# Token halves at the joints of a four-layer transformer kernel, a longer lag in the grouped experts, and one weight load issued earlier

## The edit

- Attentions 2 and 3 are here `attention(1)` and `attention(3)`. Both now start when the first half of their queries is there; the second half's columns and queries are made inside the loop at tile 0, and for `attention(1)` the second half of the values at tile 1.
- The end of `ffn2` goes by halves: the hidden projections, the second matmul and both norms (`after_ff`, `after_layer`). The multiplication by `ln2_g` and the additions are fused in other pairs than before.
- `norm` and the norm after the one-headed attention scale half 0 before they take the statistics of half 1.
- In the grouped experts the lag between projection and gating goes from 2 chunks to 4, with six hidden buffers for four, and `hidden(1)` moves into the ranking of the gates.
- The four clearings of the rotation buffers go from VectorE to ScalarE.
- The third head pair's weights are issued before the second pair's turned rows and six gate spreads of the first pair.

The diff, cut to its core:

```diff
@@ -75,7 +75,7 @@
...
-L1_LAG = 2
+L1_LAG = 4
 TIE = 1e-37
...
@@ -351,6 +357,7 @@
 
         SG = [QT[:, :], KT[:, :]]
         HID = [KX[i // 2][:, i % 2, :, :].rearrange("p h k -> p (h k)") for i in range(4)]
+        HID1 = HID + [PB[:, 0, :], PB[:, 1, :]]
         X_hi, X_lo = PT_r[0][:, :], PT_r[1][:, :]
         w_l1_lo = stage_r[:, L1_AT:L1_AT + L1W].rearrange("p (m c n) -> p m c n", m=3, c=9)
         w_l1_hi = [big_r[:, 2 * m:2 * m + 2, :].rearrange("p a n -> p (a n)")[:, 0:9 * 128]
...
@@ -556,11 +563,13 @@
             sp.wait_ge(outputs_kept, 16)
             spread_outputs(0, 0)
             spread_outputs(0, 1)
+            wait_full(sp, "y.0.7")
+            load_qkv(2)
             turn_rows(1)
             for e in range(2, E0):
                 spread_outputs(0, e)
             for hp in range(HP - 1):
-                if hp + 2 < HP:
+                if 1 <= hp < HP - 2:
                     wait_full(sp, f"y.{hp}.7")
                     load_qkv(hp + 2)
                 if hp >= 1:
...
@@ -767,6 +778,10 @@
                         act.wait_ge(ld_l1 if i == 1 else ld_l3, 16)
                     if upper_parts and 3 <= t < 3 + len(upper_parts):
                         upper(*upper_parts[t - 3])
+                    if t == 0 and i == 1:
+                        columns(2, halves=(1,))
+                    if t == 0 and i == 3:
+                        last_queries(1)
                     if t < T:
                         wait_read(act, f"s{i}.{t}")
                         act.activation(PB[:, t % 3, :], PB[:, t % 3, :], ACT.Exp, scale=8.0 ** -0.5)\
...
@@ -787,6 +802,13 @@
                         act.activation(OT[u % 2], OT_acc[u % 2], ACT.Copy).then_inc(ot_read, 1)
                     if i != 0 and t == 7:
                         out_columns(i, 0)
+
+            def last_queries(p):
+
+                columns(7, halves=(p,))
+                wait_full(act, f"q3.{p}", 1)
+                act.activation(half(QT, p), slot(f"q3.{p}")[:, 0:512], ACT.Identity, bias=col("bq3"))\
+                    .then_inc(read(f"q3.{p}"), 1)
 
             def out_columns(i, p):
 
...
@@ -844,8 +866,15 @@
                     wait_full(act, f"G.{c}", p + 1)
                     act.activation(half(SG[c % 2], p), half(slot(f"G.{c}"), p), ACT.Silu)\
                         .then_inc(read(f"G.{c}"), 1)
-                if c == L1_LAG:
+                if c == L1_LAG - 1:
                     gate_columns("gt1", GT[:, :])
+
+            wait_full(act, "U.8")
+            for rot in ROT:
+                for j in range(2):
+                    r = slice(64 * j + 32, 64 * j + 64)
+                    act.activation(rot[r, :].rearrange("p (a n) -> p a n", a=T), over(ident[r, :], T), ACT.Copy,
+                                   scale=0.0).then_inc(rot_cleared, 1)
 
             columns(4)
             split_qkv(0)
...
@@ -981,12 +1009,17 @@
 
             def norm(l, src, add=None):
 
-                for p in range(2):
-                    if add is not None:
-                        settle(add(p))
-                    stats_of(l, src, p)
-                for p in range(2):
-                    scale(l, src, p)
+                if add is not None:
+                    settle(add(0))
+                stats_of(l, src, 0)
+                if add is not None:
+                    settle(add(1))
+                    scale(l, src, 0)
+                    stats_of(l, src, 1)
+                else:
+                    stats_of(l, src, 1)
+                    scale(l, src, 0)
+                scale(l, src, 1)
                 scaled(l)
 
             def rows_of(x, p):
...
+                                         in1=over(const("sin1"), 8), op0=ALU.add, op1=ALU.mult).then_inc(read(name), 1)
+                wait_read(dve, name, reads)
                 dve.tensor_tensor(half(out, p), half(out, p), half(turned, p), ALU.add).then_inc(done, 1)
+
+            def second_queries(p):
+
+                one, two = f"q1a.{p}", f"q1b.{p}"
+                wait_full(dve, one, 1)
+                rope1_cos(one, col("bq1"), QT, p, slot(one)[:, 0:512])
+                wait_read(dve, one)
+                wait_full(dve, two, 1)
+                rope1_sin(two, col("bq1p"), QT, XAT, p, q_ready, slot(two)[:, 0:512])
 
             def add_out(i, p):
 
...
@@ -1170,15 +1217,11 @@
             add_next(1)
             values(1, row("bv1"), 1, [0])
             scale(3, X, 1)
-            values(1, row("bv1"), 1, [1])
             scaled(3)
-
-            for p in range(2):
-                rope1_cos("qa", col("bq1"), QT, p)
-                wait_read(dve, "qa", p + 1)
-                rope1_sin("qb", col("bq1p"), QT, PB[:, 0, :], p, q_ready)
+            second_queries(0)
             attention_and_norm(1, 1, 4, [(w_l1_lo[:, m], w_l1[:, m], w_l1_hi[m], FF_PARTS["w1"] + m + 1)
-                                         for m in range(2)], lambda p: lower_x("x1", X_lo, XT[1], X_hi, p))
+                                         for m in range(2)], lambda p: lower_x("x1", X_lo, XT[1], X_hi, p),
+                               {0: lambda: second_queries(1), 1: lambda: values(1, row("bv1"), 1, [1])})
 
             wait_read(dve, "rt")
             s4 = SC[:, :, :].rearrange("p t (g e) -> p (t g) e", g=4)
...
@@ -1226,6 +1269,7 @@
             for t in range(T):
                 ins = dve.match_replace(gates[:, t, :], best4[:, t, :], masked[:, t, :], -9.0)
             settle(ins)
+            hidden(1)
             settle(dve.scalar_tensor_tensor(out=gates, in0=gates, scalar=-5.0, in1=SC[:, :, :],
                                             op0=ALU.is_lt, op1=ALU.mult))
             settle(dve.tensor_reduce(wsum, gates, AX.X, ALU.add))
@@ -1233,13 +1277,9 @@
             settle(dve.reciprocal(wsum, wsum))
             settle(dve.tensor_tensor(gates, gates, over(wsum, 16, 2), ALU.mult))
             three_parts(gates, lambda i: G3[:, :, 16 * i:16 * i + 16], 16, rest)
-            for c in range(1, 9 + L1_LAG):
+            for c in range(2, 9 + L1_LAG):
                 if c < 9:
                     hidden(c)
-                if c == 8:
-                    for rot in ROT:
-                        for j in range(2):
-                            dve.memset(rot[64 * j + 32:64 * j + 64, :], 0.0).then_inc(rot_cleared, 1)
                 if L1_LAG <= c < 8 + L1_LAG:
                     gated(c - L1_LAG)
 
...
@@ -1261,10 +1301,10 @@
                 if t % 4 == 3:
                     ins.then_inc(read("o2"), 1)
                     wait_read(dve, "o2", t // 4 + 1)
+                    if t == 7:
+                        scale(6, X, 0)
                     stats_of(6, X, t // 4)
-
-            for p in range(2):
-                scale(6, X, p)
+            scale(6, X, 1)
             scaled(6)
             for p in range(2):
                 lower_x("x2", X2_lo, XT[1], X2_hi, p)
...
@@ -1378,20 +1418,32 @@
             values(3, row("bv3"), 0)
             dve.wait_ge(y1_ready, 1)
             add_ff = add_acc(XN[0], "ff", 1)
-            for p in range(2):
+            def after_ff(p):
+
                 settle(add_ff(p))
                 stats_of(8, XN[0], p)
-
-            for p in range(2):
-                scale(8, XN[0], p)
+                for t in range(4 * p, 4 * p + 4):
+                    ins = dve.scalar_tensor_tensor(out=XN[1][:, t, :], in0=XN[0][:, t, :], scalar=meanvar[:, t, 0:1],
+                                                   in1=row("ln2_g"), op0=ALU.subtract, op1=ALU.mult)
+                settle(ins)
+
+            def after_layer(p):
+
+                dve.wait_ge(ln_rstd[p], 9)
+                dve.wait_ge(x_added, 2)
+                for t in range(4 * p, 4 * p + 4):
+                    ins = dve.scalar_tensor_tensor(out=X[:, t, :], in0=XN[1][:, t, :], scalar=rstd[:, t:t + 1],
+                                                   in1=X[:, t, :], op0=ALU.mult, op1=ALU.add)
+                ins.then_inc(xn_ready[p], 1)
                 scaled(8, [p])
-                settle(dve.tensor_tensor(rows_of(XN[1], p), rows_of(XN[1], p), over(row("ln2_g"), 4), ALU.mult))
-                dve.wait_ge(x_added, 2)
-                settle(dve.tensor_tensor(rows_of(X, p), rows_of(X, p), rows_of(XN[1], p), ALU.add))
                 stats_of(9, X, p)
 
-            for p in range(2):
-                scale(9, X, p)
+            after_ff(0)
+            after_layer(0)
+            after_ff(1)
+            scale(9, X, 0)
+            after_layer(1)
+            scale(9, X, 1)
             scaled(9)
             attention_and_norm(3, 3, 10, (), lambda p: lower_x("x3", X_lo, XT[0], X_hi, p))
 
...
@@ -1529,6 +1581,8 @@
                                                 start=mask is None, stop=True, skip_group_check=True)
                                 if bb == 1:
                                     done(ins, name)
+                    if t in then:
+                        then[t]()
                     if 1 <= t <= T:
```

(126 more changed lines are left out.)

## The computation

```python
x = x + attention0(norm(x), ctx)                    # 16 heads, causal
x = x + ffn0(norm(x))                               # experts by position, gelu
x = x + attention1(norm(x), ctx)                    # 16 heads, rotary, projections
x = x + ffn1(norm(x))                               # 16 routed experts, top 4, and a shared one
x = x + attention2(norm(x), ctx)                    # one head of 128
x = x + ffn2(norm(x))                               # below
x = x + attention3(ctx, norm(x), mask)              # 16 heads, projections
x = x + ffn3(norm(x))                               # 16 experts, top 32 tokens each

# ffn2: 16 heads of 64, 8 value and 8 output experts per head, 2 chosen by sigmoid gates
q, k = rope(x @ Wq), rope(x @ Wk)
v = sum_e gate_v[e] * (x @ Wv[e])
o = softmax(q k^T / 8) v
s = ln(x + sum_e (gate_o[e] * o) @ Wo[e]) * ln1_g + ln1_b
out = ln(s + relu(s @ W1 + b1) @ W2 + b2) * ln2_g + ln2_b
```

## Where the time went without the edit

| what | value |
|---|---|
| median of three runs | 722.45 us |
| the profiled execution's own time | 721.96 us |
| its span | 720.1 us |
| TensorE busy | 596.9 us (83%) |
| VectorE busy | 493.5 us (69%) |
| GpSimd busy | 317.9 us (44%) |
| ScalarE busy | 225.5 us (31%) |
| mean granted TensorE clock | 0.931 |

### One profiled run, no edit

How to read it: one execution, slowest core, us unless ns; L and a number is a source line. 1 busy time by engine, 2 the same in 40 slices (tenths; PEclk the granted TensorE clock), 3 DMA queues, 4 the chain that set the end, 5 groups by cost and what they waited for, 6 DMA issues and landing times. The chain is left out here.

```text
span 720.1 us, 12767 instructions
## 1 busy us (share of the span) xinstructions
PE 596.9 (83%) x5205; PEld 475.4 (66%) x5205; DVE 493.5 (69%) x821; ACT 225.5 (31%) x409; POOL 317.9 (44%) x286
## 2 busy tenths in 40 slices
PE   3696777778945988979999999999897388688996
PEld 1255744566844576868898888888894334466886
DVE  3787387766466748668797977888662747576665
ACT  0265416542203442121221304040203047354440
POOL 6332134100014369659796969687506248100000
PEclk9899998969987899989999999999999789889998
DMA  9900060000000106958595959587712000008301
GB/s 274 307 2 2 1 230 1 2 1 1 1 0 0 21 11 156 246 119 210 130 249 108 257 115 238 122 208 167 185 65 113 0 1 1 1 4 310 128 32 29
DMA packets 25993, 72.89 MB, mean 101 GB/s; under 512 B 5632, under 2 KB 11504, under 8 KB 25328
## 3 DMA queue, kind: packets, MB, share of 16 engines
q1 hardware_dynamic: 23248, 65.24, 34.7%
q10 hardware_dynamic: 2688, 6.84, 3.1%
HBM read 66.76 MB, written 1.11 MB: 94 GB/s over the span
## 5 line engine op out<-in xcount | busy, mean ns | idle before, releaser
L1609 PEld LDWEIGHTS psum<-stage,big 128*128 128x128 f32 x1280 | 153.7, 193 | 8.4 <-DVE big L1452 2.2
L1609 PE MATMUL psum<-stage,big 128*128 128x128 f32 x1280 | 156.2, 277 | 3.2 <-DVE big L1452 1.8
L609 POOL TENSOR_TENSOR rstd<-vareps,minus_half 128x4 f32<-128x4 f32 x22 | 22.8, 1038 | 186.9 <-DVE vareps L967 186.9
L682 POOL TENSOR_TENSOR big<-big 128x512 f32<-128x512 f32 x43 | 55.1, 1282 | 9.5 <-DVE big L1311 9.4
L1311 DVE TENSOR_TENSOR big<-psum,big 128x1024 f32<-128x1024 f32 x43 | 52.4, 1220 | 7.4 <-PE psum L1486 4.0
L1484 PE MATMUL psum<-KX_r,ctxR_sb_r 128*128 128x512 f32 x128 | 55.3, 432 | 0.0
L1486 PE MATMUL psum<-KX_r,PT_r 128*128 128x512 f32 x128 | 50.8, 397 | 0.0
L1485 PE MATMUL psum<-stage_r,PT_r 128*128 128x512 f32 x128 | 50.5, 395 | 0.0
L833 ACT ACTIVATE KX_r<-stage 128x1280 fp32r<-128x1280 f32 x8 | 10.2, 1270 | 127.8 <-DMA stage<-in_w_l 127.8
L1539 PEld LDWEIGHTS psum<-consts_sb,PB 128*128 128x128 f32 x192 | 23.1, 153 | 39.5 <-ACT PB L772 34.5
L1021 DVE TENSOR_REDUCE mx<-psum 128x16 f32<-128x1024 f32 x24 | 29.3, 1222 | 24.0 <-PE psum L1527 23.9
(11 more groups left out here) (265 smaller groups left out, 1383.0 us busy)
## 6 DMA issues: line engine op xcount, KB each, us to landing
stage<-in_w_l SPq DMA_DIRECT2D x16, 512.0 KB, 7.3
gate_ring<-kept_outputs SPq DMA_DIRECT2D x32, 256.0 KB, 8.5
VX<-kept_outputs SPq DMA_DIRECT2D x32, 256.0 KB, 4.6
stage<-in_w_l ACTq DMA_DIRECT2D x1, 4224.0 KB, 30.8
OC<-kept_outputs SPq DMA_DIRECT2D x16, 256.0 KB, 10.0
XT<-kept_outputs SPq DMA_DIRECT2D x16, 256.0 KB, 8.8
small<-kept_outputs SPq DMA_DIRECT2D x16, 256.0 KB, 8.1
PB<-kept_outputs SPq DMA_DIRECT2D x16, 256.0 KB, 6.3
```

The costliest lines, as they stand in the source:

```text
L682: settle(pool.tensor_tensor(yb[:, :, 0:4, :], yb[:, :, 0:4, :], yb[:, :, 4:8, :], ALU.add))
L1609: ins = pe.matmul(ACC[:, 128 * t:128 * t + 128], x[:, 128 * t:128 * t + 128], w, start=first and t % 4 == 0, stop=True, skip_group_check=True)
```

## A guess before measuring

TensorE was taken as busy throughout except in four stretches where it waits, all touched by the change. Terms 5 + 5 + 6 + 2.5 - 4 = 14.5 us, of which 12.5 kept: 710 us, range 703 to 718.

## On the chip

Faster: a run takes 2.7% less time than it did.

The kernel after takes 703.08 us, the median of four runs (702.55 to 705.1), against 722.98 us before, now the median of four runs as well; the ratio is 0.9733, with a 95% interval of 0.9707 to 0.9759. That is 19.9 us less. The prediction had 710 us, 703 to 718. Two executions far above the rest of their kernel's, 874.1 us of the kernel with the load put back and 3161.76 us of the kernel before, were in a slow state; the ratios leave both out, and so does the median given for the first.

The account below looks back on a forecast made before the run.

Parts of the forecast that it names:

- The step that failed: Grouped experts of layer 2: a lag of 4 removes TensorE's 4.7 us gate-product wait and shorter ones before it, gaining 5 us.
- The early weights: Head-pair loop's second pair: issuing the third pair's weights first removes TensorE's 6.0 us wait, gaining 5 us.
- a risk beside it: Loop's first pair: late turned rows and spreads stall as much as gained, norms and attention starts eat the rest: 724 us.
- The norms by halves: Three norms: scaling half 0 before half 1's statistics uncovers GpSimd's second power, about 1.04 us plus a wait; 4 us lost.
- `ffn2`'s end and the last attention: Layer 3's end: normalized rows come earlier by halves, 5 us, plus 1 us from the feed-forward by halves.
- The second attention: Attention 2 starts without the second half of values and queries, which VectorE still does in its loop: 2.5 us gained.

## Afterwards

### Why the time came out below the forecast, inside its range

**The main cause: VectorE's clearings, which the prediction gave no share in the gain.** The stretch of the grouped experts, up to the next norm's first columns, gave 10.84 us of the 19.9 us, more than half, and the largest share of that is the move of four clearings from VectorE to ScalarE. With this move alone the kernel before went from 722.88 to 715.72 us, and this stretch shrank by 6.12 us. With the longer lag alone it went to 718.51 us, the stretch shrank by 2.65 us, and TensorE's wait stayed at 4.67 us.

The step that failed: the prediction took TensorE's 4.7 us wait for VectorE's gate product as the price of a short lag, credited the lag of 4 with removing it and the shorter waits before it, and forecast 5 us in all for this stretch. The gate product was named only because it came last. What held it up was on its own engine: four clearings 1.18 us apart, in program order ahead of it. The lag left that wait as it was. So the 4.67 us were in the sum, but for a wrong reason, and the term was 5.8 us too small. The wait had also cost clock: in the trace before the granted clock averages 0.57 over 204 to 208 us, behind the idle time, and the last three accumulations took 7.06 us instead of 5.52 us. So the clearings were worth 4.67 + 1.54 = 6.2 us. The lag's own share is what went of the waits of 1.84 and 1.11 us at the first gate columns, of which 0.39 us stayed: 2.6 us, for which the forecast had left 0.3 us. Another 0.84 us is half 0 of the norm behind, which now comes earlier. And 0.89 us is in VectorE's wait for TensorE's first projection, 0.91 us for 1.80 us: the granted clock was back at 1.00 about 6.9 us after this stretch's start in the trace after and 9.2 us after it in the trace before. That time varied between 6.3 and 9.6 us over the profiles, so this part may be from run to run. These make 10.5 of the 10.84 us.

**The early weights: right, and about as large as forecast.** Forecast 5 us, because ScalarE was stuck in order at the split of weights behind six gate spreads. With only the load put back where it was, TensorE's wait for the divided probabilities returned at 7.5 us, and the time was 709.40 us against 703.08, 4.8 us more by the ratios and 6.3 us by the medians. The prediction named a risk beside it, that turned rows and spreads come late and stall the loop as much again. It was real and smaller: 3.5 us of waiting for the rotated keys in the profile after and 1.9 us in a second profile of the same kernel. With the load behind the turned rows it was 0.90 us, with no change in time that can be measured (702.43 against 703.07 us).

**The norms by halves: right, a loss.** Forecast a loss of 4 us, from GpSimd's power (the reciprocal square root of a norm) uncovered and half 1 late while TensorE needs both halves. With the old order in three norms (behind the grouped experts, behind the one-headed attention and in the middle of `ffn2`) the kernel after took 699.34 us instead of 703.08. In the traces half 1's columns start 1.56, 1.11 and 1.57 us later against the work that feeds them, 4.2 us in all. Half 0 comes 0.84 us earlier behind the grouped experts, and little runs on it alone. In the stretch from there to the first pair's turned probabilities, 4.14 us longer in the trace after, these are 2.40 us (1.56 + 0.84) and 1.11 us; 0.6 us of it is not isolated.

**`ffn2`'s end and the last attention: direction right, size somewhat too large.** Forecast 6 us, with the loss of the norm in the middle of `ffn2` counted among the norms. TensorE's wait at this joint fell from 11.4 to 7.1 us, and from VectorE's first addition to the first transposed rows took 10.54 us instead of 14.87. Little of this is the newly fused operations, which took VectorE 2.27 us for one half, where the old ones took 2.49 us; the rest is the order by halves. The whole stretch gained 3.76 us in the pair of traces, and 2.5 to 3.8 us against the trace before in all four profiles with the new norms. With the 1.57 us that went to the norm in the middle of `ffn2` added back, that is 4.1 to 5.3 us. No run changed this part alone. The queries of half 1 now stand between the first two scores: in the last attention VectorE waits 1.85 us for the second one, so part of the earlier start is given back, as was forecast.

**The second attention: almost nothing.** Forecast 2.5 us. From its first columns to the last columns behind it TensorE took 58.74 us in the trace before and 57.53 us after. Over all profiles it is 57.55 to 58.74 us without this part of the change and 56.73 to 58.48 us with it. The term was mis-sized: the second half's columns, queries and rotation now stand behind the first scores, and VectorE still idles 1.29 and 1.02 us for them. That work was moved behind the first tile and stayed on the path. This reading is from the traces; the part was not tried alone.

**The sum.** The forecast total was 14.5 us, cut to 12.5 us for caution, and 19.9 us came. Besides the cut, the term of the grouped experts was 5.8 us too small, and the start and the end of the kernel, priced at nothing, gave 3.5 us in the pair of traces, of which 0.8 us is the new wait of GpSimd told below and most of the rest is from run to run. Two terms missed the other way: the second attention by 1.3 us in that pair, and `ffn2`'s end by 0.7 us in it and up to 1.9 us in others. The time of 703.08 us lies at the very edge of the range, and that it is inside is luck: it needed these misses to offset part of the other.

### What to carry to other kernels

When a wait names a small instruction, read what its engine did in the time before it: here housekeeping in program order ahead of it was the cause, and a deeper pipeline only moved the wait. A load behind which an in-order engine blocks should be issued by what that block delays, not by when its own data is used. Splitting a norm in halves can pay only if something runs on half 0 alone; in three norms here it uncovered a latency that the other half's statistics had covered.

### What the runs showed of the hardware that was not expected

**VectorE's scaling took four times as long beside GpSimd.** In the trace before, four scalings of 128x128 took 4.29 us, where the same four take 1.11 us elsewhere; GpSimd built two key tiles in nearly that time (VectorE, then GpSimd):

```profile
70.29 4.29 DVE L973 TENSOR_SCALAR XN<-XN,meanvar,rstd 128x128 f32<-128x128 f32 x4 [1.12 <-POOL rstd L609]
```

```profile
70.22 3.76 POOL L623 TENSOR_TENSOR KX<-KT,headcol 128x1024 f32<-128x1024 f32 x2
```

The change also makes GpSimd wait until those scalings are done, and they take 1.12 us:

```profile
68.12 1.12 DVE L1001 TENSOR_SCALAR XN<-XN,meanvar,rstd 128x128 f32<-128x128 f32 x4 [1.12 <-POOL rstd L618]
```

They take 4.29 us in all three profiles without that wait and 1.11 or 1.12 us in all five with it. TensorE was busy for most of that time, so the 3.17 us are worth 0.83 us to it: from layer 1's first norm columns to the next attention's it took 29.24 us in the trace before and 28.41 us in the trace after. The Trainium skill, page "SBUF — State Buffer", section "Who interferes with whom", says that VectorE shares one pair of ports with GpSimd, that `tensor_scalar`, the operation of these scalings, can run in a mode that uses it, and that whichever of the two issues first then holds the pair for the whole instruction while the other blocks. The trace agrees: GpSimd began first, at 70.22 us, and VectorE's first scaling, begun at 70.29 us, took 1.92 us, about as long as GpSimd's first tile (1.90 us). Which mode the scalings ran in, no trace shows.

**Like idle times may or may not cost clock.** In a second profile of the kernel after, TensorE waited 1.94 us for the rotated keys, and the 64 score matmuls behind the wait took 3.60 us. In the kernel with the old norm order it waited longer, 2.46 us, and the same matmuls took 2.08 us, with a granted clock of 1.00 over 276 to 288 us:

```profile
283.26 3.60 PE L1817 MATMUL psum<-KT,QT 64*64 64x64 f32 x64 [1.94 <-POOL KT L686]
```

```profile
278.57 2.08 PE L1812 MATMUL psum<-KT,QT 64*64 64x64 f32 x64 [2.46 <-POOL KT L686]
```

In the grouped experts the return from 1.2 to 2.4 GHz came between 6.3 and 9.6 us after the same instruction in different profiles. Two of them, 6.3 and 9.2 us, have the same code up to that point. The Trainium skill, page "TensorE: Matmul & The Clock Gate", section "What's actually happening", says that the point at which the clock rises varies by 500 ns either way with where a kernel's first matmul lands, and from run to run. The profiles agree that it varies, and here, in the middle of a kernel, it did so by 3 us. So a difference of 1 to 3 us in a single pair of traces need not come from the code.
